# A two-layer hybrid model on one core: how the feed-forward beside the selective scan applies silu

## The chip, the cores and the metric

The kernel runs on one core of a Trainium2 chip. The metric is the time of one execution in device microseconds, lower is better. The engines are TensorE (PE; its weight loads are listed apart as PEld), VectorE (DVE), ScalarE (ACT), GpSimd (POOL) and the DMA queue that SyncE (SP) feeds. Each engine works through its own list in order; semaphores order the engines against each other.

## The reference, cut to what matters

Activations are [2, 512, 512] in float32. Eight residual steps follow each other, each on a layer-normed input. Steps 2 and 4 are the same feed-forward, step 3 is a selective scan; the change touches where these meet.

```python
def _L0_ffn_ref(hidden_states, w_gate, b_gate, w_up, b_up, w_down, b_down):   # INTER = 1376
    gate = jax.nn.silu(jnp.einsum('bsh,ih->bsi', hidden_states, w_gate) + b_gate)
    up = jnp.einsum('bsh,ih->bsi', hidden_states, w_up) + b_up
    return jnp.einsum('bsi,hi->bsh', gate * up, w_down) + b_down

# in the scan, for d = 1024 channels and 16 states, over 512 positions
    dA = jnp.exp(dt_t[..., None] * A)
    state = state * dA + (dt_t * u_t)[..., None] * B_t[:, None, :]
    y = jnp.einsum('bdn,bn->bd', state, C_t)

x = x + _L0_attn_a_ref(_layernorm(x), ...)
x = x + _L0_ffn_ref(_layernorm(x), ...)
x = x + _L0_attn_b_ref(_layernorm(x), ...)      # the scan
x = x + _L0_ffn_ref(_layernorm(x), ...)
```

Attention, a low-rank expert layer twice and a gated layer that keeps the larger half follow in the second layer.

## The kernel before, in words

The two batches are staggered: `schedule()` writes one list of items, and each engine walks it. While batch 0 is in its scan, batch 1 is in its first feed-forward; while batch 1 is in its scan, batch 0 is in its second. So there are two scan stretches, at about 540 to 830 us and 953 to 1248 us of the span, and each has a feed-forward beside it.

**The scan.** A scan is 64 groups: 4 pairs of channel tiles (`j`) by 16 states (`g`). Group n passes through all engines:

- ScalarE makes the decays of the pair (`decays`, L1435: two Exp of 128x512 into a ring of three slots).
- VectorE multiplies in the inputs (`inputs`, L1841, 128x1024) and runs the recurrence (`tensor_tensor_scan`, L1867, 128x1026).
- TensorE turns the states, two position tiles at a time, into PSUM bank 5 (`states_turned(0)` and `states_turned(1)`, four transposes of L761 each). Bank 5 is a single buffer: the second half waits until ScalarE has drained the first, and the next group's first half until ScalarE has drained the second.
- ScalarE drains each half with two Copies that scale by C (`states_kept`, L1420), and TensorE sums the result over states into banks 6 and 7 (`outputs`, L1027).

On ScalarE, iteration n keeps group n - 2: Copies of its first half, one decay of group n + 1, Copies of its second half, the other decay. On TensorE, group n is: first half turned, outputs of the group before, a piece of the feed-forward (six matmuls of L747), second half turned, outputs. VectorE may be up to two groups ahead of TensorE, because the states have three slots (`G_RING`). Once per pair some groups carry more: the time steps of the next pair (on ScalarE Abs and Exp at g = 3 and 4, two Ln at g = 6, L1411; on VectorE, two pairs of instructions at g = 7 to 10, the later pair L1819 and L1820; on TensorE two more matmuls at g = 0 and 1), the inputs of the pair (g = 15) and the skip connection (g = 1).

**The feed-forward beside it.** The inner width is 11 tiles of 128 ("units" k = 0 to 10). Units 2 to 10 are spread over the scan by `ff_beside` and `FF_GROUPS = 6`: one unit takes six groups, a piece in each (gate in two pieces, half of the down product of the unit before, up in two pieces, the other half of the down product). All gate and up products use PSUM bank 4 in turn: the up product can't begin before ScalarE has drained the gate. With unit k's gate in bank 4, ScalarE (`ff_silu`, in its iteration 2, 8, 14, ... of the scan, so while TensorE is in group 1, 7, 13, 19, 25, 31, 37, 43, 49) writes `g = ps + b_gate` by Identity (L1304) and `t = tanh(g / 2)` (L1306). VectorE (`fmul_tanh`, after the recurrence of group 3, 9, 15, ... 51) computes `(t + 1) * g` (L1776), `(up + b_up) *` that (L1778), and the high and low float32r parts of half of it (L1780, L1781) that the down product needs. silu(g) = g (1 + tanh(g/2)) / 2, so the factor one half is put into the last two.

A function of ScalarE outside the loaded table set needs an ACT_TABLE_LOAD, which is placed automatically ahead of the instruction that needs it. In the feed-forward that has no scan beside it, ScalarE applies Silu straight from PSUM (`fproj`, L1363).

Of the kernel before, what the change touches and what calls it, by code (L numbers as in the profile page):

```python
# [22 lines left out]
F32 = mybir.dt.float32  # L23
# [3 lines left out]
ALU = mybir.AluOpType  # L27
ACT = mybir.ActivationFunctionType
# [6 lines left out]
FK = -(-INTER // P)  # L35
# [32 lines left out]
FF_GROUPS, FF_FIRST, FF_AHEAD = 6, 2, 2  # L68
# [65 lines left out]
def ff_beside(n):  # L134

    k, r = n // FF_GROUPS + FF_FIRST, n % FF_GROUPS
    if k >= FK:
        return ("down", k - 1, r) if k == FK and r < 2 else None
    return [("gate", k, 0), ("gate", k, 1), ("down", k - 1, 0), ("up", k, 0), ("up", k, 1), ("down", k - 1, 1)][r]
# [115 lines left out]
a_scores a_max a_max_split a_max_turned a_max_rows a_max_in_0 a_max_in_1 a_ones_in a_scores_T a_exp a_values a_quad_kept a_quad_turned a_normed o_turned o_hi o_lo a_out  # L255
f_gate f_up f_tanh f_gated f_mul f_split f_acc
m_proj m_pad_zero m_pad m_conv m_silu m_ssm m_ssm_kept m_rms_in m_rms_sqrt m_rows m_turned m_rows_kept m_bc_out m_bc_in_0 m_bc_in_1 m_bc_in_2 m_bc_in_3
# [21 lines left out]
def hybrid_layers(nc, x_d, units_d, const_d, small_d, bdown_d, out_d):  # L279
# [18 lines left out]
    with ExitStack() as ctx:  # L298
# [3 lines left out]
        s = {n: ctx.enter_context(nc.semaphore(n)) for n in SEMS}  # L302
# [147 lines left out]
        def col(name, lo=0, hi=None):  # L450
            a, b = (CONST if name in CONST else SMALL)[name]
            t = const if name in CONST else small
            return t[:, a + lo:(a + hi if hi is not None else b)]
# [13 lines left out]
        def counting(eng, step=None):  # L467
# [26 lines left out]
            def reuse(name, sem, depth=1, step=1):  # L494

                uses[name] = uses.get(name, 0) + 1
                if uses[name] > depth:
                    eng.wait_ge(sem, step * (uses[name] - depth))

            def f_reuse():  # L500

                uses["f"] = uses.get("f", 0) + 1
                if uses["f"] > 2:
                    eng.wait_ge(s["unit_used"], down_units[uses["f"] - 3] + 1)
# [9 lines left out]

            return dict(did=did, go=go, own=own, need=need, reuse=reuse, f_reuse=f_reuse, skip_f=skip_f, f_done=f_done)

# [750 lines left out]
        def _(act):  # L1267
# [32 lines left out]
            def ff_silu(k, bank=4):  # L1300

                need(s["f_gate"])
                reuse("f_g", s["f_mul"])
                did(A(f_g[:, :], ps[:, bank], ACT.Identity, bias=col("b_gate", k, k + 1)), s["f_gated"])  # L1304
                c["f_done"]()
                go(A(f_s[:, :], f_g[:, :], ACT.Tanh, scale=0.5), s["f_tanh"])  # L1306
                c["skip_f"]()

            def attn_maxima(b, k):
# [81 lines left out]
            def scan(b, j, g):  # L1391
# [66 lines left out]
                if place == 4 and k + FF_FIRST < FK:  # L1458
                    ff_silu(k + FF_FIRST)
                if g == 6 and later:  # L1460
# [163 lines left out]
        def _(dve):  # L1624
            c = counting(dve, s["dve_step"])
            did, go, need, reuse = c["did"], c["go"], c["need"], c["reuse"]
            V = nc.vector
# [145 lines left out]
            def fmul_tanh(k, bank=4):  # L1773
                need(s["f_gated"])
                need(s["f_tanh"])
                did(V.scalar_tensor_tensor(f_g[:, :], f_s[:, :], 1.0, f_g[:, :], ALU.add, ALU.mult))  # L1776
                need(s["f_up"])
                did(V.scalar_tensor_tensor(f_s[:, :], ps[:, bank], col("b_up", k, k + 1), f_g[:, :], ALU.add, ALU.mult), s["f_mul"])  # L1778
                c["f_reuse"]()
                did(V.tensor_scalar(f_hi[:, k % 2], f_s[:, :], 0.5, None, ALU.mult))  # L1780
                did(V.scalar_tensor_tensor(f_lo[:, k % 2], f_s[:, :], 0.5, f_hi[:, k % 2].bitcast(F32), ALU.mult, ALU.subtract), s["f_split"])  # L1781

            def mproj(b, i):
# [24 lines left out]
            def scan(b, j, g):  # L1808
# [64 lines left out]
                if place == FF_GROUPS - 1 and k + FF_FIRST < FK:  # L1873
                    fmul_tanh(k + FF_FIRST)
                if g == PER_PAIR - 1:
# [385 lines left out]
```

## Time and profile before

| | us |
|---|---|
| three timed runs | 2687.49, 2699.69, 2702.78 (median 2699.69) |
| the profiled execution | 2675.79 |
| its span, first to last instruction | 2674.0 |
| busy in the span: PE, PEld, DVE, ACT, POOL | 2307.4, 1749.1, 1966.1, 1487.1, 952.8 |

The profiled execution is a single one and lies 24 us below the median of the timed runs. Busy shares are averages over stages with different limits; the two scans are read by themselves. Group numbers n of the first scan (0 to 63) are used for places: group 5 starts on TensorE at 568.25 us, group 25 at 660.59 us.

### The profile page before, as it was taken

How to read it: one execution, taken by the hardware profiler on the slowest of the kernel's cores; microseconds unless marked ns; L12 is line 12 of the kernel's file. 1: busy time of each engine (PE TensorE's matmuls, PEld its weight loads, DVE VectorE, ACT ScalarE, POOL GpSimd, SP SyncE). 2: the span in 40 equal slices, each digit the busy share in tenths (PEclk: the TensorE clock that was granted, in tenths of full speed). 3: DMA queues.
4: the chain of work that ended last, by engine and by line, in shares of the span. 5: the costliest groups of instructions: out<-in, count | busy, mean ns of one | idle time of the engine just before them, and what ended most of it. 6: DMA issues, size and time to landing. Idle time of an engine off the chain costs nothing.

```text
span 2674.0 us, 35779 instructions
## 1 busy us (share of the span) xinstructions
PE 2307.4 (86%) x12152; PEld 1749.1 (65%) x12152; DVE 1966.1 (74%) x3049; ACT 1487.1 (56%) x3000; POOL 952.8 (36%) x872
## 2 busy tenths in 40 slices
PE   5999989878778878777996999998899999988677
PEld 4345367656656656665775788876688887866556
DVE  4845843699998679999536778874778785299996
ACT  1652730478764377766112666662566665488941
POOL 3031156200043300023665476754556755521110
PEclk8996999989999989999998999999899999999889
DMA  6342257131111132110331011112111211210000
GB/s 221 74 136 72 65 169 229 63 123 56 56 44 40 52 142 63 57 44 28 83 107 51 25 60 48 56 48 60 36 48 44 60 43 59 76 38 17 13 1 32
DMA packets 95515, 182.93 MB, mean 68 GB/s; under 512 B 10376, under 2 KB 11016, under 8 KB 94184
## 3 DMA queue, kind: packets, MB, share of 16 engines
q1 hardware_dynamic: 95336, 180.65, 22.4%
q8 instruction: 99, 1.62, 0.2%
q14 instruction: 80, 0.66, 0.1%
HBM read 150.27 MB, written 29.95 MB: 67 GB/s over the span
## 4 chain that ended last, share of the span: by engine, by line
PE 57%; DVE 24%; issue 9%; ACT 6%; DMA 2%; POOL 1%; SPq 1%; DVEq 0%; ACTq 0%; POOLq 0%
PE ps L747 48%; PE ps L761 6%; DVE m L1841 3%; PE ps L908 2%; DVE m L1867 2%; DVE f_lo L1634 2%; DVE k_low L2057 1%; DMA stack_scratch<-a 1%; DVE tables L2057 1%; ACT tables L1420 1%; PE ps L1027 1%; DVE k_rows L2064 1%; DVE f_hi L1633 1%; DVE hT_lo L1662 1%; DVE k_rows L2067 1%
## 5 line engine op out<-in xcount | busy, mean ns | idle before, releaser
L685 POOL TENSOR_SCALAR w_hi<-w_in 128x512 fp32r<-128x512 f32 x351 | 252.0, 718 | 1202.3 <-DMA w_in<-units 615.5
L686 POOL TENSOR_TENSOR w_lo<-w_in,w_hi 128x512 fp32r<-128x512 f32 x351 | 481.7, 1372 | 29.3
L747 PE MATMUL ps<-hT_hi,w_lo 128*128 128x512 f32 x864 | 363.1, 420 | 27.5 <-DVE loose L1761 8.2
L747 PE MATMUL ps<-hT_hi,w_hi 128*128 128x512 f32 x864 | 345.8, 400 | 0.0
L747 PE MATMUL ps<-hT_lo,w_hi 128*128 128x512 f32 x864 | 345.1, 399 | 0.0
L1867 DVE TENSOR_TENSOR_SCAN m<-m,m 128x1026 f32<-128x1026 f32 x128 | 303.2, 2369 | 6.2 <-ACT m L1435 0.3
L1420 ACT ACTIVATE tables<-ps,m 128x256 f32<-128x256 f32 x512 | 214.0, 469 | 139.3 <-PE ps L761 128.4
L761 PE MATMUL ps<-tables,m 128*128 128x128 f32 x1024 | 168.0, 288 | 136.3 <-DVE m L1867 64.4
L761 PEld LDWEIGHTS ps<-tables,m 128*128 128x128 f32 x1024 | 119.4, 145 | 198.7 <-ACT tables L1420 123.4
L747 PEld LDWEIGHTS ps<-hT_hi,w_lo 128*128 128x128 f32 x864 | 167.9, 194 | 70.2 <-issue 14.0
L747 PE MATMUL ps<-g,g 128*128 128x128 f32 (+3 forms) x704 | 173.2, 394 | 37.2 <-ACT g L1497 14.8
L747 PEld LDWEIGHTS ps<-hT_hi,w_hi 128*128 128x128 f32 x864 | 166.9, 193 | 38.1
L747 PEld LDWEIGHTS ps<-hT_lo,w_hi 128*128 128x128 f32 x864 | 168.1, 195 | 29.9
L747 PEld LDWEIGHTS ps<-g,g 128*128 128x128 f32 x704 | 121.2, 192 | 99.2 <-issue 60.4
L1435 ACT ACTIVATE m<-m_rows,negA 128x512 f32<-128x512 f32 x256 | 183.9, 722 | 2.8 <-DVE m L1851 2.5
L747 PE MATMUL ps<-w_hi,g 128*128 128x512 f32 x512 | 175.7, 406 | 2.8 <-DVE g L1956 2.8
L1677 DVE TENSOR_REDUCE a<-ps 128x2 f32<-128x1024 f32 x128 | 151.7, 1222 | 34.0 <-PE ps L747 32.8
L1027 PE MATMUL ps<-tables 128*128 128x128 f32 x1024 | 161.1, 280 | 2.9 <-DVE m L1831 1.2
L1510 ACT ACTIVATE g<-ps 128x256 f32<-128x256 f32 (+2 forms) x192 | 89.9, 487 | 130.0 <-PE ps L761 129.9
L1841 DVE TENSOR_TENSOR m<-m,m 128x1024 f32<-128x1024 f32 x128 | 160.7, 1256 | 1.5 <-PE ps L761 1.5
L1345 ACT ACTIVATE a<-ps 128x512 f32<-128x512 f32 x256 | 134.4, 602 | 45.5 <-PE ps L747 45.2
L1637 DVE TENSOR_TENSOR x_sb<-x_sb,ps 128x512 f32<-128x512 f32 x120 | 80.9, 683 | 101.5 <-PE ps L747 100.9
(266 smaller groups left out, 5244.7 us busy)
## 6 DMA issues: line engine op xcount, KB each, us to landing
w_in<-units SPq DMA_DIRECT2D x362, 256.0 KB, 2.7
w_hi<-halves_scratch SPq DMA_DIRECT2D x57, 256.0 KB, 2.7
w_lo<-halves_scratch SPq DMA_DIRECT2D x57, 256.0 KB, 3.2
stack_scratch<-a SPq DMA_DIRECT2D x48, 256.0 KB
a<-stack_scratch SPq DMA_DIRECT2D x64, 192.0 KB, 4.3
m<-bc_scratch SPq DMA_DIRECT2D x8, 1024.0 KB, 8.0
halves_scratch<-w_hi SPq DMA_DIRECT2D x29, 256.0 KB, 3.3
halves_scratch<-w_lo SPq DMA_DIRECT2D x29, 256.0 KB, 3.5
```

The lines of the kernel that those rows point to most:

```text
L685: c["did"](nc.gpsimd.tensor_scalar(w_hi[:, r], w, 1.0, 1.0, ALU.mult, ALU.mult), s["unit_hi"])
L686: c["did"](nc.gpsimd.tensor_tensor(w_lo[:, r], w, w_hi[:, r].bitcast(F32), ALU.subtract), s["unit_split"])
L747: ins = T.matmul(out, lhsT, rhs, start=start, stop=stop)
L761: ins = T.transpose(out, in_, ident)
L1027: ins = T.matmul(ps[:, 6 + r, t * P:(t + 1) * P], m_hT[:, t, r * P:(r + 1) * P], ident, start=(g, t) == (0, 0), stop=(g, t) == (N_ST - 1, ...
L1345: go(A(a_pT[:, kT % 2 * 4 + pair * 2 + h], ps[:, a_bank["head", b, kT, 2 * pair + h]], ACT.Exp, scale=A_DK ** -0.5), s["a_exp"])
L1420: go(A(m_hT[:, t], ps[:, 5, t % 2 * 2 * P:(t % 2 + 1) * 2 * P], ACT.Copy, scale=m_C[:, t, st:st + 1]), s["m_hT_kept"])
L1435: go(A(m_dA[:, n % DA_RING * NG + r, 1:SEG], m_dt[:, tile % 4], ACT.Exp, scale=negA[:, tile * N_ST + st:tile * N_ST + st + 1]), s["m_dA"])
L1510: go(A(g_pT[:, 0:t + 1, t * P:(t + 1) * P], ps[:, 4 + t % 2, 0:(t + 1) * P].rearrange("p (a c) -> p a c", c=P), ACT.Copy), s["g_pT_act"])
L1677: go(V.reduce_max(top[:, :, pair * TT + r], ps[:, pair * 2:pair * 2 + 2], AX.X), s["a_max"])
L1841: go(V.tensor_tensor(m_st[:, slot:slot + NG, 1:SEG], m_dtx, m_bc[:, g].unsqueeze(1).broadcast_to([P, NG, L]), ALU.mult), s["m_u"])
L1867: V.tensor_tensor_scan(states, m_dA[:, dA:dA + NG].rearrange("p a t -> p (a t)"), states, 0.0, ALU.mult, ALU.add)\
```

## The change: silu by its own function

In the two scans, and nowhere else:

- ScalarE applies Silu with the gate's bias straight from bank 4 (`ff_gate`), in place of Identity and Tanh, at the same place of its list. A new step `ff_high`, four iterations later (iterations 6, 12, ... 54), copies the product's high part.
- VectorE multiplies up product and gate at the same place as before (`fmul_whole`, one instruction), and two groups later (after the recurrence of group 5, 11, ... 53) subtracts the high part to make the low part (`flow`, one instruction).
- The last unit's two down pieces move from groups 52 and 53 to groups 55 and 56.
- The semaphore f_tanh becomes f_second. It tells VectorE in the scan that the high part is there, and in the attention stage, which keeps Identity and Tanh, that Tanh is done. `latest` waits for the newest product.

```diff
--- before.py
+++ after.py
@@ -135,7 +135,7 @@

     k, r = n // FF_GROUPS + FF_FIRST, n % FF_GROUPS
     if k >= FK:
-        return ("down", k - 1, r) if k == FK and r < 2 else None
+        return ("down", k - 1, r - 3) if k == FK and r in (3, 4) else None
     return [("gate", k, 0), ("gate", k, 1), ("down", k - 1, 0), ("up", k, 0), ("up", k, 1), ("down", k - 1, 1)][r]


@@ -253,7 +253,7 @@
 ln_stat ln_sqrt ln_rows ln_turned ln_hi ln_lo
 a_proj a_hi a_lo a_stack_out_0 a_stack_out_1 a_stack_in_0 a_stack_in_1 a_stack_in_2 a_stack_in_3 a_v a_v_kept a_ones a_kept_ones
 a_scores a_max a_max_split a_max_turned a_max_rows a_max_in_0 a_max_in_1 a_ones_in a_scores_T a_exp a_values a_quad_kept a_quad_turned a_normed o_turned o_hi o_lo a_out
-f_gate f_up f_tanh f_gated f_mul f_split f_acc
+f_gate f_up f_gated f_second f_mul f_split f_acc
 m_proj m_pad_zero m_pad m_conv m_silu m_ssm m_ssm_kept m_rms_in m_rms_sqrt m_rows m_turned m_rows_kept m_bc_out m_bc_in_0 m_bc_in_1 m_bc_in_2 m_bc_in_3
 m_dt_pre m_dt_exp m_dt_ln m_dt_clip m_dt_sub m_dt m_st_zero m_dA m_u m_h m_hT m_hT_kept m_y m_y_kept
 g_v g_v_kept g_k g_q g_swap g_cos g_rot g_roped g_q_high g_k_split g_q_split g_scores g_shift g_exp g_inv g_p g_turned g_pT_act g_pT_dve
@@ -497,6 +497,10 @@
                 if uses[name] > depth:
                     eng.wait_ge(sem, step * (uses[name] - depth))

+            def latest(name, sem):
+
+                eng.wait_ge(sem, uses[name])
+
             def f_reuse():

                 uses["f"] = uses.get("f", 0) + 1
@@ -512,7 +516,7 @@
                 if uses.get("f", 0):
                     eng.wait_ge(s["f_split"], uses["f"])

-            return dict(did=did, go=go, own=own, need=need, reuse=reuse, f_reuse=f_reuse, skip_f=skip_f, f_done=f_done)
+            return dict(did=did, go=go, own=own, need=need, reuse=reuse, latest=latest, f_reuse=f_reuse, skip_f=skip_f, f_done=f_done)

         a_bank = attn_places()
         for b in range(B):
@@ -1303,8 +1307,20 @@
                 reuse("f_g", s["f_mul"])
                 did(A(f_g[:, :], ps[:, bank], ACT.Identity, bias=col("b_gate", k, k + 1)), s["f_gated"])
                 c["f_done"]()
-                go(A(f_s[:, :], f_g[:, :], ACT.Tanh, scale=0.5), s["f_tanh"])
+                go(A(f_s[:, :], f_g[:, :], ACT.Tanh, scale=0.5), s["f_second"])
                 c["skip_f"]()
+
+            def ff_gate(k):
+
+                need(s["f_gate"])
+                reuse("f_g", s["f_mul"])
+                go(A(f_g[:, :], ps[:, 4], ACT.Silu, bias=col("b_gate", k, k + 1)), s["f_gated"])
+
+            def ff_high(k):
+
+                c["latest"]("f_g", s["f_mul"])
+                c["f_reuse"]()
+                go(A(f_hi[:, k % 2], f_s[:, :], ACT.Copy), s["f_second"])

             def attn_maxima(b, k):
                 j = k // TT - 1
@@ -1456,7 +1472,9 @@
                     decays(n + 1, r)
                 k, place = divmod(local + FF_AHEAD, FF_GROUPS)
                 if place == 4 and k + FF_FIRST < FK:
-                    ff_silu(k + FF_FIRST)
+                    ff_gate(k + FF_FIRST)
+                if place == 2 and 0 < k <= FK - FF_FIRST:
+                    ff_high(k - 1 + FF_FIRST)
                 if g == 6 and later:
                     time_steps_2()
                 if local == GROUPS - 1:
@@ -1772,13 +1790,23 @@

             def fmul_tanh(k, bank=4):
                 need(s["f_gated"])
-                need(s["f_tanh"])
+                need(s["f_second"])
                 did(V.scalar_tensor_tensor(f_g[:, :], f_s[:, :], 1.0, f_g[:, :], ALU.add, ALU.mult))
                 need(s["f_up"])
                 did(V.scalar_tensor_tensor(f_s[:, :], ps[:, bank], col("b_up", k, k + 1), f_g[:, :], ALU.add, ALU.mult), s["f_mul"])
                 c["f_reuse"]()
                 did(V.tensor_scalar(f_hi[:, k % 2], f_s[:, :], 0.5, None, ALU.mult))
                 did(V.scalar_tensor_tensor(f_lo[:, k % 2], f_s[:, :], 0.5, f_hi[:, k % 2].bitcast(F32), ALU.mult, ALU.subtract), s["f_split"])
+
+            def fmul_whole(k):
+                need(s["f_gated"])
+                need(s["f_up"])
+                go(V.scalar_tensor_tensor(f_s[:, :], ps[:, 4], col("b_up", k, k + 1), f_g[:, :], ALU.add, ALU.mult), s["f_mul"])
+
+            def flow(k):
+                need(s["f_second"])
+                c["f_reuse"]()
+                go(V.tensor_tensor(f_lo[:, k % 2], f_s[:, :], f_hi[:, k % 2].bitcast(F32), ALU.subtract), s["f_split"])

             def mproj(b, i):
                 if i == 0:
@@ -1871,7 +1899,9 @@
                     inputs(after // PER_PAIR, after % PER_PAIR)
                 k, place = divmod(local + FF_AHEAD, FF_GROUPS)
                 if place == FF_GROUPS - 1 and k + FF_FIRST < FK:
-                    fmul_tanh(k + FF_FIRST)
+                    fmul_whole(k + FF_FIRST)
+                if place == 1 and 0 < k <= FK - FF_FIRST:
+                    flow(k - 1 + FF_FIRST)
                 if g == PER_PAIR - 1:
                     held.append(b * (DT // 2) + j)
                     if j + 1 == DT // 2:
```

## Rows read from the trace of the kernel before

**Rows 1.** Windows: length, busy PE, PEld, DVE, ACT, POOL (instructions), PE clock, DMA share, GB/s.
```profile
540.00:740.00 200.00, 160.21 (x938) 125.42 (x939) 184.24 (x145) 154.47 (x301) 0.96 (x2) 0.95 0.21 72
953.00:1155.00 202.00, 158.61 (x932) 123.84 (x932) 185.59 (x148) 154.68 (x302) 0.00 (x0) 0.96 0.23 77
568.25:574.81 6.56, 3.58 (x23) 2.73 (x23) 6.36 (x5) 6.50 (x11) 0.00 (x0) 1.00 0.28 94
574.81:578.68 3.87, 3.38 (x23) 2.82 (x23) 3.77 (x5) 2.90 (x7) 0.00 (x0) 1.00 0.27 93
592.21:597.42 5.21, 4.93 (x22) 4.05 (x23) 5.14 (x4) 2.34 (x6) 0.00 (x0) 0.67 0.49 175
647.45:652.88 5.43, 4.94 (x22) 4.02 (x22) 5.33 (x5) 2.89 (x7) 0.00 (x0) 0.69 0.45 126
656.74:660.59 3.85, 3.36 (x22) 2.81 (x22) 3.78 (x4) 2.90 (x7) 0.00 (x0) 1.00 0.37 106
660.59:664.86 4.27, 3.59 (x22) 2.84 (x23) 4.20 (x4) 4.00 (x9) 0.00 (x0) 1.00 0.08 31
```

**Rows 2.** The chain that ended last, first scan up to 740 us, by line.
```profile
by line: issue 20.7%; PE ps L747 20.3%; PE ps L761 12.5%; DVE m L1841 10.2%; ACT tables L1420 6.6%; PE ps L1027 6.0%; DVE m L1867 5.6%; DVE tables L1819 2.1%; DVE m_rows L1820 2.1%; ACT m_rows L1401 2.1%; DVE tables L1814 1.8%; ACT m L1435 
```

**Rows 3.** The same chain from 740 us to the scan's end.
```profile
by line: issue 41.1%; DVE m L1841 29.8%; DVE m L1867 15.3%; PE ps L761 2.1%; DVE m L1831 1.7%; DVE loose L1778 1.7%; DVE f_lo L1781 1.5%; PE ps L747 1.5%; PE ps L1027 1.4%; DVE m L1823 1.3%; DVE loose L1776 1.3%; ACT tables L1420 1.3%; DVE 
```

**Rows 4.** Waits, 545 to 740 us: total us, times, longest.
```profile
DVE loose L1778 <- PE ps L747: 9.4, 3, 4.2
PE ps L761 <- DVE m L1867: 7.7, 6, 2.1
```

**Rows 5.** The same waits, 545 to 712 us (groups 1 to 37).
```profile
PE ps L761 <- DVE m L1867: 3.4, 3, 2.1
```

**Rows 6.** The same waits, 740 to 832 us.
```profile
PE ps L761 <- DVE m L1867: 17.2, 13, 2.3
```

**Rows 7.** VectorE's timeline: start, length, line, tiles; groups 24 to 29.
```profile
659.42 0.69 DVE L1819 TENSOR_TENSOR tables<-w_in,tables 128x512 f32<-128x512 f32 x1
...
667.65 0.68 DVE L1776 SCALAR_TENSOR_TENSOR loose<-loose 128x512 f32<-128x512 f32 x1
668.37 0.75 DVE L1778 SCALAR_TENSOR_TENSOR loose<-ps,tables,loose 128x512 f32<-128x512 f32 x1
...
670.35 2.29 DVE L1867 TENSOR_TENSOR_SCAN m<-m,m 128x1026 f32<-128x1026 f32 x1
...
673.79 2.29 DVE L1867 TENSOR_TENSOR_SCAN m<-m,m 128x1026 f32<-128x1026 f32 x1
```

**Rows 8.** TensorE's timeline, group 25 and the turn behind it.
```profile
660.59 0.66 PE L761 MATMUL ps<-tables,m 128*128 128x128 f32 x4 [0.49 <-ACT tables L1420]
...
661.87 0.47 PE L747 MATMUL ps<-hT_hi,w_lo 128*128 128x512 f32 x1 [0.18 <-ACT loose L1304]
...
664.86 0.66 PE L761 MATMUL ps<-tables,m 128*128 128x128 f32 x4 [0.49 <-ACT tables L1420]
```

**Rows 9.** ScalarE's timeline in group 25.
```profile
661.04 0.69 ACT L1304 ACTIVATE loose<-ps,tables 128x512 f32<-128x512 f32 x1
661.76 0.63 ACT L1306 ACTIVATE loose<-loose 128x512 f32<-128x512 f32 x1
662.30 0.82 ACT L1420 ACTIVATE tables<-ps,m 128x256 f32<-128x256 f32 x2
```

**Rows 10.** ScalarE's timeline in group 5, where Ln runs.
```profile
568.82 1.28 ACT L1411 ACT_TABLE_LOAD   x1
570.12 1.15 ACT L1411 ACTIVATE w_in<-w_in 128x512 f32<-128x512 f32 x2
...
572.01 1.28 ACT L1435 ACT_TABLE_LOAD   x1
```

**Rows 11.** ScalarE's timeline ahead of the second scan.
```profile
938.32 0.69 ACT L1363 ACTIVATE loose<-ps,tables 128x512 f32<-128x512 f32 x1
939.03 1.28 ACT L1275 ACT_TABLE_LOAD   x1
```

## The prediction on record

> **What bounds the kernel now.** I read the busy shares by stretch first, then the chain that ended last, the waits, and single groups on three timelines. In the first scan up to 740 us VectorE is busy 184 of 200 us, ScalarE 154, TensorE 160 [rows 1]. By that alone VectorE is the bound. The chain says otherwise: up to 740 us it runs mostly through TensorE's matmuls and turns, with ScalarE's Copies (L1420) between them, and the recurrence and its inputs hold under a fifth [rows 2]. After 740 us it is VectorE, with inputs and recurrence together at 45% [rows 3]. The waits agree. In the first part VectorE stood 9.4 us, in three places, for an up product, and TensorE waited 7.7 us for a recurrence [rows 4]; in the second part that wait is 17.2 us in 13 places [rows 6].
>
> So there are two cycles of nearly the same length. One is VectorE: a recurrence every 3.44 us, and once in six groups a feed-forward block of 2.70 us, 667.65 to 670.35 [rows 7]; six groups take at most 23.3 us. The other is a ring of TensorE and ScalarE: turn half a group, drain it, turn the other half, drain it. It takes 3.85 us in a plain group and 4.27 in one with a gate [rows 1]; six take 23.5. In the gate group the up product waits until Identity has drained bank 4, 0.18 us beyond its turn [rows 8], and Identity and Tanh delay the first Copies [rows 9]. VectorE may run two groups ahead, so whichever cycle is longer sets the pace.
>
> **What leaves VectorE.** Four instructions become two. The block of 2.70 us becomes one multiplication (0.75, as L1778) and, two groups later, one subtraction (taken as the 0.69 of L1819, two tensors of the same shape) [rows 7]; with a gap of 0.03 each that is 1.50. VectorE saves 1.2 us a unit, 21.6 over 18 units, where it sets the pace.
>
> **What comes to ScalarE.** Identity and Tanh go, 0.69 and 0.63 [rows 9]; Silu comes (0.69, same shape, bias and source [rows 11]), and a Copy of the high part. No row has that Copy. I take Tanh's 0.63, which also goes from SBUF to SBUF, between the bounds 0.41 (one of the two smaller Copies that take 0.82 [rows 9]) and Identity's 0.69. That is small. The loads are not. Exp and Silu don't share a table set here: the first Exp behind a Silu has a load of 1.28 [rows 11], while Tanh between the decays has none [rows 9]. So every gate costs one load ahead of Silu and one ahead of the next Exp: 18 a scan, less one where group 37's Ln follows Silu and the Exp behind it reloads in any case. 34 loads by 1.28 are 43.6 us of ScalarE.
>
> **What a gate group becomes.** The trace has the pattern already. In group 5 ScalarE runs a load, two Ln (1.15 together), the Copies of the first half, a load, a decay [rows 10], and the ring takes 6.56 us [rows 1]. Silu is 0.46 shorter than the two Ln, so a gate group takes 6.10. TensorE alone would be done sooner: on group 5's times Silu ends at 570.81, the up piece starts 0.14 later, and from there to the next group's first turn are 2.99 [rows 8], which is 573.94, against 574.35 by ScalarE. So it is 1.83 over today's 4.27.
>
> The Trainium skill (ScalarE: Activation LUTs, section What ACT_TABLE_LOAD costs) puts a switch at 1283 ns for the load and about 1380 ns for a drain. The row agrees with the first and not with the second: Ln starts 0.02 after its load ends [rows 10]. By the page, the 13 loads of a scan that lie in the ring's slow part would each be 1.36 dearer, and the sum below 35 us larger.
>
> **The sum for one scan.**
> (1) Gates in groups 7, 13, 19, 25 and 31 cost 1.83 each, 9.15. In group 1 the load and Silu replace Identity and Tanh (+0.75) and an Exp of the time steps reloads (+1.3): 2.05. Together 11.2.
> (2) Group 37 has its Exp reload today; Silu and its load in place of Identity and Tanh add 0.7 (1.28 + 0.69 - 1.32, rounded up for the start).
> (3) The low part. ScalarE's Copy sits where Identity sits, 0.45 after the group's first turn [rows 8, 9], and its signal is there at about 1.2. ScalarE idles 0.95 of 3.85 in a plain group [rows 1], which hides it, except in group 5, ahead of Ln: +0.6. VectorE waits for it, and what stands behind that wait is the next recurrence: it starts 1.95 after that turn and ends 2.29 later, so the next group is turned after about 4.27 instead of 3.85. That is 0.4 in each of groups 11, 29 and 35. In group 23 two time-step instructions of 0.69 [rows 7] follow the subtraction: 1.9. In group 17 TensorE's time-step matmuls cover it. Together 3.7.
> (4) Given back: before group 38 the ring waits in three places for a recurrence, 3.4 us [rows 5], where it would wait 0.49 each for ScalarE anyway [rows 8]; that slack of 1.9 takes up delay. The group behind the longest of these waits ran at a granted clock of 0.67 and took 5.21; without the wait I take 3.85, 1.4 less [rows 1]. Together -3.3.
> (5) From group 38 on VectorE sets the pace. In group 39 the part of the block behind the up product is 1.98, 668.37 to 670.35 [rows 7], and becomes 0.78: -1.2. Groups 45 and 51 save 1.2 each, less a wait for the high part that I put at 0.4, as in item 3: -1.6. The subtraction in group 41 adds 0.8, and late up products behind the gates of 43 and 49 I put at 0.5. Together -1.5. The gates themselves hide there behind the 17.2 us that TensorE waits for recurrences [rows 6], and so do the down pieces that move to groups 55 and 56; without that cover a piece is at most six matmuls of 0.47 [rows 8], 2.8 us.
>
> 11.2 + 0.7 + 3.7 - 3.3 - 1.5 = 10.8 us. The second scan is built alike and its first part has the same shares [rows 1]: 21.6 for both, so 22. The profiled execution goes from 2675.79 to about 2698. It lies 24 us under the median of the timed runs; on that median, 2699.69, I predict 2722 us, 0.8% slower.
>
> **The rivals.**
> *VectorE's relief decides (faster).* VectorE is busy 92% of the first part [rows 1], and its block stands on the chain of the second [rows 3]. If a gate group had 1.8 us to spare, the 1.2 us a unit would count in full: 2699.7 - 21.6 = 2678. Against it: the ring is the longer cycle today, 23.5 to 23.3, and becomes 5 x 3.85 + 6.10 + 0.4 = 25.8 against VectorE's 22.1. It decides only from a gate group under about 4.4 us. Chance 0.10.
> *The loads are hidden (no change).* ScalarE idles 45 of 200 us [rows 1], and a scan's 17 loads are 22. But the idle time lies in pieces under 1 us, one a group, and a load comes whole and in order. About 2700, from 2690 to 2710. Chance 0.18.
> *The stops lower TensorE's clock.* Behind one group with Ln, where TensorE had stood twice for ScalarE, the granted clock was 0.69, between the levels 1.2 and 2.4 GHz, and the group took 5.43 us; behind group 5, with the same stops, it was 1.00 and 3.87 [rows 1]. Should it follow the gates of groups 7, 13, 19, 25 and 31 each time, that is 1.58 by 5 by 2, 16 us more: 2738. Silu's stop is the shorter one, so I take this as the lesser case. Chance 0.16.
> *A switch holds ScalarE for twice its row*, as a drain behind each load would: another 1.28 for each of 13 loads a scan, 33 us more: 2755. Against it stands the 0.02 between load and Ln [rows 10]. Chance 0.04. The page named above says it with its own figure.
> My forecast, 2710 to 2735, has 0.52. That one table set serves Silu and Exp, and no load comes, is excluded by [rows 11].
>
> **How the numbers follow.** A measurement of this kernel tells about 0.5%, 13.5 us, from no change. Slower by more than that: the clock case, the double load and nearly nine tenths of the forecast, 0.66. Within: most of the hidden case and the forecast's lower end, 0.24. Faster: 0.10. The range 2690 to 2745 takes in the hidden case, the forecast and the clock case, and leaves out VectorE's relief and the double load. The forecast's own 2710 to 2735 comes from items 3 to 5, each uncertain by about its half in both scans, and the Copy's bounds.
>
> **What would show it.** ScalarE: 34 more loads in the two scans, 18 of them ahead of Silu, each 1.28. Gate groups take about 6.1 us from first turn to first turn. VectorE's busy time falls by about 21 us, and its waits grow by more. Group 38 is turned about 12 us later in its scan than now, and the scan ends 11 later. I am wrong if gate groups take 4.3 us, if VectorE waits less than today, or if the part after group 38 changes by more than 3 us.

## The result, and the profile after

The changed kernel took 2728.05 us (median of four runs) where the kernel before took 2700.62 beside it (four runs): a ratio of 1.0114, 95% interval 1.0084 to 1.0145. A second set of runs gave 1.0129 (1.0100 to 1.0159), 2726.47 against 2691.80. By the medians it is slower by 27.4 and 34.7 us; 2722 were predicted, 22 us more than before. The profiled execution took 2719.48 us with a span of 2717.7, against 2675.79 and 2674.0.

Most of it lies in the two scans. Two windows from the first turn of group 0 to the last turn of group 63 show this, first of the kernel before, then of the changed one (columns as in rows 1):

```profile
542.97:829.41 286.44, 223.49 (x1348) 177.42 (x1349) 268.19 (x195) 213.18 (x424) 27.45 (x14) 0.96 0.16 53
958.56:1245.69 287.13, 222.64 (x1348) 176.52 (x1348) 268.14 (x195) 213.06 (x424) 27.51 (x14) 0.96 0.17 55
```

```profile
542.14:846.16 304.02, 228.61 (x1349) 181.47 (x1349) 257.71 (x177) 234.31 (x441) 25.06 (x14) 0.94 0.15 50
975.61:1279.72 304.11, 228.59 (x1348) 181.44 (x1348) 257.44 (x177) 234.29 (x441) 25.35 (x14) 0.94 0.16 52
...
```

The scans are 17.6 and 17.0 us longer, 34.6 together, of the 43.7 by which the spans differ. The part behind the second scan is 9.7 us longer too, with the same instructions: it took 1428.3 us in the one trace of the kernel before and 1436.5 to 1442.4 in all thirteen others, so that trace was a quick one, and a difference to it may be some us too large. In the scans VectorE is busy 21.2 us less, ScalarE 42.4 us more. And one number stands out that the sum of the prediction did not have: TensorE is busy 11.1 us more with the same instructions, and its granted clock is 0.94 instead of 0.96. Outside the scans the instructions are the same, but executions differ there: in the fourteen traces of this case the first scan begins between 535.8 and 554.9 us. So scans are compared below by their own length.

ScalarE's groups of the changed kernel (line, operation, tiles, count; busy us, mean ns; idle time before). L1451 is the decay, L1317 Silu, L1323 the high part, L1421 the Exp of the time steps:

```profile
L1451 ACT ACT_TABLE_LOAD x20 | 25.7, 1283 | 0.4
L1317 ACT ACT_TABLE_LOAD x18 | 23.1, 1283 | 0.3
L1317 ACT ACTIVATE loose<-ps,tables 128x512 f32<-128x512 f32 x18 | 12.4, 687 | 0.2
L1323 ACT ACTIVATE f_hi<-loose 128x512 fp32r<-128x512 f32 x18 | 11.3, 626 | 0.0
L1421 ACT ACT_TABLE_LOAD x2 | 2.6, 1283 | 0.0
```

The decays had 6 loads before, Silu in the scans and the time steps' Exp none: 34 more, as counted ahead. Silu takes 687 ns (0.69 taken), the high part 626 (0.63 taken). On VectorE the two instructions that are left wait, for the up product (L751) and for the high part (L1323):

```profile
L1804 DVE SCALAR_TENSOR_TENSOR loose<-ps,tables,loose 128x512 f32<-128x512 f32 x18 | 13.5, 748 | 24.9 <-PE ps L751 24.8
L1809 DVE TENSOR_TENSOR f_lo<-loose,f_hi 128x512 fp32r<-128x512 f32 x18 | 13.2, 736 | 35.8 <-ACT f_hi L1323 35.8
```

A gate group from TensorE's side (group 19, answering to [rows 8]) and from ScalarE's (answering to [rows 9]):

```profile
639.24 0.65 PE L765 MATMUL ps<-tables,m 128*128 128x128 f32 x4 [0.49 <-ACT tables L1436]
...
641.94 0.47 PE L751 MATMUL ps<-hT_hi,w_lo 128*128 128x512 f32 x1 [1.61 <-ACT loose L1317]
...
645.35 0.66 PE L765 MATMUL ps<-tables,m 128*128 128x128 f32 x4 [0.90 <-ACT tables L1436]
```

```profile
639.82 1.28 ACT L1317 ACT_TABLE_LOAD   x1
641.11 0.69 ACT L1317 ACTIVATE loose<-ps,tables 128x512 f32<-128x512 f32 x1
641.70 0.83 ACT L1436 ACTIVATE tables<-ps,m 128x256 f32<-128x256 f32 x2
642.55 1.28 ACT L1451 ACT_TABLE_LOAD   x1
643.85 0.72 ACT L1451 ACTIVATE m<-m_rows,negA 128x512 f32<-128x512 f32 x1
```

The up product now waits 1.61 us for Silu where it waited 0.18 for Identity, the Exp load stands between the Copies of the two halves, and the group takes 6.11 us instead of 4.28. But gates are not the only long groups. The windows of groups 5 to 8, 10, 17, 18 and 22 to 24 (answering to the single groups of [rows 1]; the clock is the third figure from the end):

```profile
568.90:575.98 7.08, 3.58 (x22) 2.73 (x22) 5.76 (x6) 7.02 (x12) 0.00 (x0) 1.00 0.24 87
575.98:581.43 5.45, 4.95 (x23) 4.11 (x23) 5.35 (x5) 2.91 (x7) 0.00 (x0) 0.69 0.32 99
581.43:587.54 6.11, 3.59 (x23) 2.84 (x23) 5.91 (x6) 6.05 (x10) 0.00 (x0) 1.00 0.00 0
587.54:591.39 3.85, 3.36 (x22) 2.81 (x22) 2.10 (x3) 2.90 (x7) 0.00 (x0) 1.00 0.02 4
...
595.25:599.10 3.85, 3.36 (x23) 2.81 (x23) 3.82 (x3) 2.91 (x7) 0.00 (x0) 1.00 0.38 112
...
627.01:634.24 7.23, 6.37 (x24) 4.28 (x24) 7.17 (x5) 4.75 (x10) 0.00 (x0) 0.76 0.02 8
634.24:639.24 5.00, 4.51 (x18) 3.58 (x18) 3.18 (x2) 3.48 (x8) 0.00 (x0) 0.66 0.31 105
...
655.75:662.07 6.32, 6.17 (x23) 5.16 (x23) 0.99 (x1) 2.91 (x7) 0.00 (x0) 0.53 0.45 136
662.07:667.67 5.60, 3.36 (x22) 2.84 (x23) 4.42 (x5) 3.87 (x8) 0.00 (x0) 1.00 0.09 34
667.67:673.09 5.42, 4.92 (x23) 4.03 (x23) 5.22 (x5) 2.35 (x6) 0.00 (x0) 0.69 0.30 97
...
```

Group 8, behind a gate, runs at the full clock in 3.85 us, and so do the groups behind the next three gates. Group 10 is cured, as item 4 said: 3.85 where it took 5.21. But groups 6, 17, 18, 22 and 24 run partly or nearly wholly at the lower level, 1.2 GHz, and take 6.7 us more than before (5.45, 7.23, 5.00, 6.32 and 5.42 against 3.87, 5.91, 3.64, 5.43 and 3.85); in the second scan 8.3 us more. Up to the turn of group 38 the first scan has lost 18.1 us, the second 17.5; without these five groups it would be 11.4 and 9.3, where the prediction had 12.3 (its items 1 to 4).

### The profile page after: what moved, and what is told of

Its sections match the earlier page's. It is cut to its first block, busy times and chain, and to the rows that moved or that the text cites. A ratio compares the mean times of both kernels' runs of the same rounds, so it can differ in the third digit from the quotient of the medians.

```text
span 2717.7 us, 35745 instructions
## 1 busy us (share of the span) xinstructions
PE 2326.9 (86%) x12152; PEld 1767.6 (65%) x12152; DVE 1948.4 (72%) x3013; ACT 1531.4 (56%) x3034; POOL 951.1 (35%) x872
## 4 chain that ended last, share of the span: by engine, by line
PE 59%; DVE 21%; ACT 8%; issue 8%; DMA 1%; POOL 1%; SPq 0%; DVEq 0%; ACTq 0%; POOLq 0%
PE ps L751 49%; PE ps L765 7%; PE ps L912 2%; ACT tables L1436 2%; DVE m L1895 2%; DVE m L1869 2%; PE ps L1031 2%; DVE f_lo L1652 2%; DVE k_low L2087 1%; DVE tables L2087 1%; DMA stack_scratch<-a 1%; DVE k_rows L2094 1%; DVE f_hi L1651 1%; ACT m L1451 1%; DVE hT_lo L1680 1%
## 5 line engine op out<-in xcount | busy, mean ns | idle before, releaser
L751 PE MATMUL ps<-hT_hi,w_lo 128*128 128x512 f32 x864 | 363.4, 421 | 43.8 <-ACT loose L1317 19.6
L751 PE MATMUL ps<-hT_hi,w_hi 128*128 128x512 f32 x864 | 345.6, 400 | 0.0
L751 PE MATMUL ps<-hT_lo,w_hi 128*128 128x512 f32 x864 | 345.3, 400 | 0.0
L751 PEld LDWEIGHTS ps<-hT_hi,w_lo 128*128 128x128 f32 x864 | 167.8, 194 | 86.7 <-issue 32.3
L751 PE MATMUL ps<-g,g 128*128 128x128 f32 (+3 forms) x704 | 173.2, 394 | 37.9 <-ACT g L1515 14.8
L751 PEld LDWEIGHTS ps<-hT_hi,w_hi 128*128 128x128 f32 x864 | 167.1, 193 | 38.4
L751 PEld LDWEIGHTS ps<-hT_lo,w_hi 128*128 128x128 f32 x864 | 168.0, 194 | 29.8
L751 PEld LDWEIGHTS ps<-g,g 128*128 128x128 f32 x704 | 121.3, 192 | 99.8 <-issue 60.6
L1451 ACT ACTIVATE m<-m_rows,negA 128x512 f32<-128x512 f32 x256 | 184.0, 722 | 3.0 <-DVE m L1879 2.5
L751 PE MATMUL ps<-w_hi,g 128*128 128x512 f32 x512 | 175.7, 406 | 2.8 <-DVE g L1986 2.8
L1869 DVE TENSOR_TENSOR m<-m,m 128x1024 f32<-128x1024 f32 x128 | 158.8, 1241 | 11.5 <-PE ps L765 11.4
```

What stands on the lines that cost most here:

```text
L751: ins = T.matmul(out, lhsT, rhs, start=start, stop=stop)
L1451: go(A(m_dA[:, n % DA_RING * NG + r, 1:SEG], m_dt[:, tile % 4], ACT.Exp, scale=negA[:, tile * N_ST + st:tile * N_ST + st + 1]), s["m_dA"])
L1869: go(V.tensor_tensor(m_st[:, slot:slot + NG, 1:SEG], m_dtx, m_bc[:, g].unsqueeze(1).broadcast_to([P, NG, L]), ALU.mult), s["m_u"])
```

## The experiments

All times are ratios to the kernel before, run beside it on the same chip. "Scans" is the change of the two scans' lengths together, in the one profiled execution.

| kernel | ratio (95%) | scans, us |
|---|---|---|
| changed kernel, two sets | 1.0114 (1.0084 to 1.0145), 1.0129 (1.0100 to 1.0159) | +34.6, +30.1 |
| Tanh gate, no loads | 1.0011 (0.9982 to 1.0040) | +0.2 |
| before, loads added | 1.0152 (1.0095 to 1.0209) | +43.1 |
| Silu, both parts on VectorE | 1.0080 (1.0051 to 1.0109) | +21.7 |
| only the high part moved, two sets | 1.0080 (1.0052 to 1.0108), 1.0066 (1.0044 to 1.0089) | +10.6, +12.8 |
| changed, filler matmuls | 1.0145 (1.0116 to 1.0173) | +35.2 |
| changed, high part earlier | 1.0051 (1.0028 to 1.0073) | +18.7 |
| the same, Silu's load in a wait | 1.0011 (0.9984 to 1.0039) | +7.8 |
| before, Identity earlier | 0.9992 (0.9966 to 1.0018) | +3.7 |
| only the high part moved, earlier | 1.0003 (0.9981 to 1.0025) | -4.7 |
| spread: both of the last two | 0.9959 (0.9939 to 0.9979) | -10.7 |

**The loads, taken away and added alone.** The first theory was that the loads are the cost and the rest small. Three kernels test it, and a fourth moves only the high part.

```diff
-                go(A(f_g[:, :], ps[:, 4], ACT.Silu, bias=col("b_gate", k, k + 1)), s["f_gated"])
+                go(A(f_g[:, :], ps[:, 4], ACT.Tanh, bias=col("b_gate", k, k + 1)), s["f_gated"])
```

> The changed kernel with one word changed: the gate is Tanh, a function that stands in the same table as Exp, so the 34 further table loads go and everything else of the change stays (silu is left out, the gate is a plain tanh). Theory (the loads behind the gate are the cost, and the lower clock in five groups comes with them): the gate groups go from 6.10 us to about 3.9 to 4.3, the group that holds the wait for the high part stays as it is (+1.7 us in group 23, +0.3 in three others), and the time is 2690 to 2708 us, within 0.3% of before. Rival (the wait of the low part for the high part, and what it pushes back on VectorE, is the cost): 2722 to 2730 us, as the changed kernel.

Measured: 2689.08 against 2686.74 us, 1.0011. Group 7 takes 4.27 us, group 23 still 5.61.

```diff
                     ff_silu(k + FF_FIRST)
+                    ready(ACT.Silu)
```

> The kernel before with nothing of the change but its table loads: behind each feed-forward Tanh of the scans stands a Silu over one column, so the loads of Silu's and then of Exp's table are both added at the place where the change has one or both of them. Theory (loads): two loads of 1.28 us stand between the gate group's Tanh and its decay, so five or six gate groups of a scan grow by 2.5 us or more, the time is 2725 to 2745 us. Rival (the wait for the high part): no such wait is added, 2700 to 2706 us.

Measured: 2732.33 us, 1.0152. Both loads stand in the gate group, ahead of the one-column Silu (L1275) and of the decay (L1435); the group (here group 7) takes 7.00 us, 2.73 more than before. ScalarE's timeline there:

```profile
577.17 1.28 ACT L1275 ACT_TABLE_LOAD   x1
578.46 0.20 ACT L1275 ACTIVATE spare<-eps 128x1 f32<-128x1 f32 x1
...
579.55 1.28 ACT L1435 ACT_TABLE_LOAD   x1
```

```diff
                 go(A(f_g[:, :], ps[:, 4], ACT.Silu, ...), s["f_gated"])
+                c["skip_f"]()
...
-                    ff_high(k - 1 + FF_FIRST)
...
-                    flow(k - 1 + FF_FIRST)
...
                 did(V.scalar_tensor_tensor(f_s[:, :], ps[:, 4], ..., f_g[:, :], ALU.add, ALU.mult), s["f_mul"])
+                c["f_reuse"]()
+                split(f_hi[:, k % 2], f_lo[:, k % 2], f_s[:, :], s["f_split"])
```

> The changed kernel with the high part back on VectorE, straight behind the up product and ahead of the low part: Silu and its loads stay on ScalarE, the hand-over of the high part between the two engines goes. Theory (loads): 2714 to 2726 us, slower than before by 0.5% or more. Rival (the hand-over): 2698 to 2706 us.

Measured: 2710.78 us, 1.0080. In this set before stood at 2686.74, where the expectations took about 2700; so 24 us slower, in the theory's part, and a third short of the changed kernel's loss.

```diff
-                go(A(f_g[:, :], ps[:, 4], ACT.Silu, bias=col("b_gate", k, k + 1)), s["f_gated"])
+                did(A(f_g[:, :], ps[:, 4], ACT.Identity, bias=col("b_gate", k, k + 1)), s["f_gated"])
+                c["f_done"]()
+                go(A(f_s[:, :], f_g[:, :], ACT.Tanh, scale=0.5), s["f_second"])
```

> The changed kernel with the gate of before: ScalarE makes Identity and Tanh, VectorE multiplies them, and only the high part moves to ScalarE, with the low part behind it on VectorE; no table load is added. Theory (loads): 2700 to 2710 us, the 3 to 4 us a scan of the late high part being all that stays. Rival (the hand-over): 2720 to 2730 us.

(The factor 0.5 and VectorE's product of Tanh and Identity come back with them.) Measured: 2712.13 us, 1.0080, 25 us slower: the rival's figure. So the first theory fell in part. The loads cost, alone and inside the change, and they go when Tanh takes Silu's place. But a kernel without one added load loses as much time as the one with all of them and no high part on ScalarE (both 1.0080; in the traced scans it is half, 10.6 us against 21.7). The kernel with the Tanh gate didn't show it in its time, though it has the same late high part; it also has one instruction less a unit on ScalarE and one less on VectorE than this one. Its groups 23 and 24 of the first scan are long all the same (5.61 and 5.08 us against 3.86 and 3.85 before), and others make up for it: 9 and 10 (3.86 and 3.85 against 5.42 and 5.21) and 37 (7.13 against 7.80). New theory: the high part, made on ScalarE in the iteration in which VectorE wants it, has a price of its own, and a larger one than item 3's.

**Is the lower clock a part of it, and where from?** The changed kernel again, and the changed kernel with TensorE kept at work in the gate's stop:

> The changed kernel itself once more, for a second trace and a time beside the next three. Theory (two parts: waits of the gate groups and of the late high part, 11 to 12 us a scan; and TensorE's own instructions taking longer at the lower clock, 5 to 6 us a scan): slower than before by 1.0 to 1.4%, TensorE's busy time within a scan 227 to 230 us again (223 before), its long groups at 6, 17, 18, 22 and 24 again. Rival (the longer groups were the chance of one execution): other groups are long, TensorE's busy time in a scan back to 222 to 225 us, about 0.8% slower.

Measured: 2726.47 against 2691.80 us, 1.0129. TensorE is busy 231.7 and 231.1 us in the scans. Groups 6, 22 and 24 of the first scan are long again (6.25, 6.31 and 5.41 us, clocks 0.59, 0.55 and 0.68), 17 and 18 are not (5.91 and 3.64); in the second scan 6, 17, 18 and 22 are long and 24 is not.

All fourteen traces, two scans each, sort these places. Group 6 is longer than 5 us in 11 of the 12 scans with the high part late, and in 1 of 14 without (the kernel with Silu's load in a wait is left out, as that load stands in group 6). Group 22 is longer than 5 us in 11 of the 12 scans with the Silu gate, and in 1 of 14 with no added loads (with the loads alone, in 1 of 2). Groups 17 and 18 go with neither: they take 7.06 and 5.00 us in the first scan of the spread kernel too, which is the fastest. So the lower clock of group 6 goes with the late high part, and that of group 22 with Silu. This is a count over kernels that differ in more than one thing; no run changes the clock alone.

```diff
                 if part == 0:
+                    if kind == "up" and k >= FF_FIRST:
+                        for _ in range(6):
+                            T.matmul(ps[0:32, 0, 0:P], zeros[:, :], ident, start=False, stop=False)
                     claim(4, s["f_gated" if kind == "gate" else "f_mul"])
```

> The changed kernel with six small matmuls on TensorE ahead of each wait for Silu in the scans (weights of zeros, 32 columns of them, 128 columns moved, added to a sum that is running anyway), some 1.3 us of work in the 1.6 us in which TensorE waits there. Theory (the idle time behind the gate is what the later, slower groups follow from): the gate groups stay at 6.1 us, groups 17, 18, 22 and 24 come back to 5.9, 3.6, 5.4 and 3.9 us, the busy time of the scan's other matmuls falls by 4 to 6 us a scan, and the time is 6 to 12 us less than the changed kernel's. Rival (the clock falls for another reason, or small matmuls do not count): the same groups long, within 4 us of the changed kernel.

Measured: 2731.84 us, 1.0145: no gain. The filler fits into the wait (TensorE's timeline, group 7; each matmul shows as two), and these are the windows of the two scans for all of TensorE, then for the filler's line alone:

```profile
584.61 1.50 PE L999 MATMUL ps<-tables,zeros 128*32 128x128 f32 x12
```

```profile
544.26:850.45 306.19, 245.73 (x1456) 195.61 (x1456) 256.51 (x177) 234.33 (x441) 26.38 (x14) 0.93 0.15 50
978.02:1280.62 302.60, 240.25 (x1457) 191.46 (x1457) 256.45 (x177) 234.43 (x441) 27.47 (x14) 0.95 0.16 52
```

```profile
544.26:850.45 306.19, 14.52 (x108) 11.75 (x108) 0.93 0.15 50
978.02:1280.62 302.60, 14.43 (x108) 11.65 (x108) 0.95 0.16 52
```

Without the filler TensorE is busy 231.2 and 225.8 us, 457.0 together, as the changed kernel's 457.2; groups 17, 18, 22 and 24 take 7.26, 5.00, 6.32 and 5.41 us in the first scan, 7.27, 3.64, 5.46 and 4.73 in the second. So filling the gate's stop with these matmuls does not bring the clock back. Other fillers, and other stops, were not tried.

**The late high part.** In four kernels it stands one iteration earlier.

```diff
-                if place == 2 and 0 < k <= FK - FF_FIRST:
+                if place == 1 and 0 < k <= FK - FF_FIRST:
                     ff_high(k - 1 + FF_FIRST)
```

> The changed kernel with the high part one iteration earlier on ScalarE, so that VectorE's low part does not wait for it. Theory (the hand-over is a cost of its own, 5 us a scan as the kernel with only the high part moved showed): group 23 from 5.6 back to 3.9 us, groups 11, 29 and 35 from 4.15 to 3.85, and 6 to 10 us less than the changed kernel. Rival (the loads are all, and the hand-over only moves waits that come anyway, as with the Tanh gate): within 3 us of the changed kernel.

Measured: 2707.70 us, 1.0051, against 1.0129 for the changed kernel in the same set: 0.78% of 2691.80, 21 us (the medians are 18.8 apart, the traced scans 11.4 and 15.9). The theory's sign holds, and the size is more than it said. The same edit on the kernel that has no added loads, with that kernel beside it:

> The gate of before (Identity and Tanh, both where they stood), the high part on ScalarE one iteration ahead of the low part; no table load is added. Against the kernel with only the high part moved, which has it in the low part's own iteration, only that place differs. Theory (the late high part is a cost of its own, direct waits of 3 us a scan and the lower clock that comes with them): 12 to 24 us less than that kernel, 0.1 to 0.5% faster than before, as the spread kernel. Rival (ScalarE's further 0.63 us a unit is the cost of that kernel): within 5 us of it, 0.5% or more slower than before.

> The kernel with only the high part moved, once more, as the other half of the pair on this chip: 0.5 to 1.1% slower than before if its first time stands.

Measured: 2692.17 us, 1.0003, and 2709.12 us, 1.0066; the difference is 0.63%, 17 us, and 17.5 in the traced scans. The late high part alone costs that. The second half of the theory missed: the early kernel is no faster than before. How it does is seen in the first scan, groups 6 and 23 to 25, in windows. With the high part in the low part's iteration:

```profile
570.79:576.68 5.89, 5.40 (x23) 4.47 (x23) 5.79 (x5) 2.90 (x7) 0.00 (x0) 0.63 0.28 92
...
649.91:655.51 5.60, 3.36 (x22) 2.83 (x23) 4.43 (x5) 3.87 (x8) 0.00 (x0) 1.00 0.34 116
655.51:660.25 4.74, 3.34 (x22) 2.81 (x23) 4.54 (x5) 3.25 (x7) 0.00 (x0) 1.00 0.34 111
660.25:665.15 4.90, 3.32 (x22) 2.81 (x23) 4.80 (x5) 3.65 (x8) 0.00 (x0) 1.00 0.01 3
```

and one iteration earlier:

```profile
584.71:588.58 3.87, 3.38 (x22) 2.82 (x22) 3.77 (x4) 2.90 (x7) 0.00 (x0) 1.00 0.34 111
...
659.68:663.53 3.85, 3.36 (x23) 2.81 (x23) 3.78 (x4) 2.90 (x7) 0.00 (x0) 1.00 0.45 163
663.53:667.39 3.86, 3.37 (x22) 2.80 (x22) 3.69 (x4) 2.90 (x7) 0.00 (x0) 1.00 0.37 112
667.39:671.67 4.28, 3.59 (x23) 2.84 (x23) 4.21 (x4) 4.00 (x9) 0.00 (x0) 1.00 0.08 25
```

VectorE's timeline in these groups, late first, with the low part at L1813 and the recurrences at L1899:

```profile
651.01 0.69 DVE L1813 SCALAR_TENSOR_TENSOR f_lo<-loose,f_hi 128x512 fp32r<-128x512 f32 x1 [3.96 <-ACT f_hi L1325]
...
653.07 2.30 DVE L1899 TENSOR_TENSOR_SCAN m<-m,m 128x1026 f32<-128x1026 f32 x1
...
657.81 2.29 DVE L1899 TENSOR_TENSOR_SCAN m<-m,m 128x1026 f32<-128x1026 f32 x1
...
662.71 2.29 DVE L1899 TENSOR_TENSOR_SCAN m<-m,m 128x1026 f32<-128x1026 f32 x1
```

then earlier:

```profile
658.99 2.29 DVE L1899 TENSOR_TENSOR_SCAN m<-m,m 128x1026 f32<-128x1026 f32 x1
...
663.73 2.30 DVE L1899 TENSOR_TENSOR_SCAN m<-m,m 128x1026 f32<-128x1026 f32 x1
...
668.63 2.29 DVE L1899 TENSOR_TENSOR_SCAN m<-m,m 128x1026 f32<-128x1026 f32 x1
```

The recurrences come at the same distances in both kernels, 4.74 and 4.90 us, since VectorE has time steps to do there. Early, VectorE is ahead and TensorE does not feel it: 3.85, 3.86, 4.28. Late, VectorE has stood 3.96 us for the high part and its lead is gone; TensorE then turns the groups at VectorE's distances, 5.60, 4.74, 4.90. TensorE's waits at the ends of groups 24 and 25, with the late part:

```profile
660.25 0.63 PE L765 MATMUL ps<-tables,m 128*128 128x128 f32 x4 [1.40 <-DVE m L1899]
665.15 0.63 PE L765 MATMUL ps<-tables,m 128*128 128x128 f32 x4 [1.58 <-DVE m L1899]
```

And of these two kernels only the late one has the lower clock in group 6, in both scans (5.89 and 6.02 us against 3.87 and 3.86). Group by group, the late kernel's scans are 10.1 and 7.3 us longer: 3.2 in each are the direct waits (groups 5, 11, 23, 29 and 35), 3.0 and 3.3 the groups where TensorE then waits for a recurrence (15, 24, 25, 27 and 30), 2.0 and 2.2 group 6. Most of the rest is group 18, slow in one scan of either kernel (+1.3 and -1.4).

**What the loads cost once that is gone.** Silu's load is put into ScalarE's wait, with the early high part kept:

```diff
                 for r in range(2):
+                    if gated and r:
+                        decays(n + 1, 1)
+                        ready(ACT.Silu)
                     if local >= 2:
                         states_kept(n - 2, 2 * r)
                         states_kept(n - 2, 2 * r + 1)
-                    decays(n + 1, r)
+                    if not (gated and r):
+                        decays(n + 1, r)
```

> The changed kernel with the high part one iteration earlier and, in the gate's iteration, another order on ScalarE: the second decay goes ahead of the second half of the states, and Silu's table is loaded there by a one-column Silu, in the 1.5 us in which ScalarE waits for TensorE; both loads of a unit stay. Theory (a load costs what it delays, and nothing in a wait): gate groups 4.6 to 5.1 instead of 6.10 us, 10 to 14 us less than the kernel with the high part earlier alone, which is 2692 to 2702 us where before has 2692. Rival (each load costs its 1.28 us and more wherever it stands): within 4 us of the kernel with the high part earlier alone, 0.4 to 0.6% slower than before.

Measured: 2698.55 against 2694.36 us, 1.0011, no longer to be told from before. The time is the theory's (11 us shorter scans than without the edit), its places are not. Windows of group 12, which now holds Silu's load, and of the gate group 13:

```profile
606.27:611.46 5.19, 3.37 (x22) 2.80 (x23) 5.12 (x4) 4.99 (x10) 0.00 (x0) 1.00 0.29 101
611.46:615.80 4.34, 3.36 (x22) 2.81 (x22) 4.17 (x4) 4.14 (x8) 0.00 (x0) 1.00 0.00 0
```

Together 9.53 us, against 8.14 before and 9.94 in the changed kernel (3.83 and 6.11). So the load sits mostly on the path again, one group ahead, and the ring gains 0.4 us a gate, some 4 us in ten gates. Group 37 with the one ahead gains 0.7 in each scan. A further 3.5 us is no gain of the edit: in the trace without it three gate groups of the first scan took 7.28 us, at a clock of 0.77, instead of 6.11. What is left, some 2 us, has no one cause.

**A version that beats both.** No loads, the gate's bank drained earlier and the high part early, as a diff to the kernel with only the high part moved (`ff_gate` is left with Identity alone, `ff_tanh` has the Tanh):

```diff
-                if place == 4 and k + FF_FIRST < FK:
+                if place == 3 and k + FF_FIRST < FK:
                     ff_gate(k + FF_FIRST)
-                if place == 2 and 0 < k <= FK - FF_FIRST:
+                if place == 4 and k + FF_FIRST < FK:
+                    ff_tanh(k + FF_FIRST)
+                if place == 1 and 0 < k <= FK - FF_FIRST:
                     ff_high(k - 1 + FF_FIRST)
```

> No table load is added: Identity and Tanh as before, Identity one iteration earlier so that the bank of the gate is free when TensorE wants it, the high part on ScalarE one iteration ahead of the low part. Theory (loads and hand-over are the whole loss, and both are gone): gate groups 3.85 instead of 4.27 us, faster than before by 0 to 10 us. Rival (ScalarE's further 0.63 us a unit, 33 units, lies on the path): slower than before by 8 to 20 us, as the kernel with only the high part moved.

Measured: 2679.61 against 2691.80 us, 0.9959 (0.9939 to 0.9979): 11 us faster than before (the scans hold 18 units, not the rival's 33), and the scans agree, 282.70 and 280.19 us:

```profile
547.21:829.91 282.70, 221.72 (x1348) 177.43 (x1348) 262.88 (x186) 215.74 (x433) 25.68 (x14) 0.96 0.17 54
959.62:1239.81 280.19, 220.64 (x1349) 176.23 (x1349) 262.83 (x186) 215.15 (x432) 25.80 (x14) 0.96 0.18 58
```

The early Identity alone, on the kernel before:

```diff
+                if place == 3 and k + FF_FIRST < FK:
+                    ff_identity(k + FF_FIRST)
                 if place == 4 and k + FF_FIRST < FK:
-                    ff_silu(k + FF_FIRST)
+                    ff_tanh(k + FF_FIRST)
```

> The kernel before with one edit: Identity of the gate one iteration earlier on ScalarE, Tanh where it was; the high and low parts stay on VectorE. Theory (what made the spread kernel faster is that the bank of the gate is free in time): gate groups 3.85 instead of 4.27 us, 0.42 us in five to eight groups of each scan, 4 to 8 us less than before. Rival (the gain of the spread kernel was the VectorE instruction that it saves, 0.45 us a unit): within 3 us of before.

Measured: 2693.83 against 2694.36 us, 0.9992. The gate groups do fall to 3.85 us (only 25 stays at 4.30), and the time does not move: the theory's mechanism without its gain. In the first scan groups 27 and 28 take 5.64 and 5.43 us instead of 4.08 and 3.81, the second of them at a clock of 0.69, as groups 9 and 10 did before (in the second scan group 27 took 5.64 before already). What is won at the gates is lost waiting for VectorE: at the ends of groups 9 and 27 TensorE now stands 2.65 and 2.27 us for a recurrence, where it stood 2.05 and 0.70.

```profile
593.77 0.63 PE L761 MATMUL ps<-tables,m 128*128 128x128 f32 x4 [2.65 <-DVE m L1882]
...
676.25 0.85 PE L761 MATMUL ps<-tables,m 128*128 128x128 f32 x4 [2.27 <-DVE m L1882]
```

In the spread kernel, whose VectorE has one instruction less a unit, these groups take 3.86 and 4.13 us. Neither half of the spread kernel gains alone: the two cycles that the prediction named are so near each other that both have to get shorter.

## Why the prediction was right, and which term was mis-sized

The predicted time, 2722 us, and the sign held. Its steps:

- *What bounds the kernel* and *what leaves VectorE*: right. VectorE is busy 21.2 us less in the scans (21 predicted), and the kernel is slower. (The 4.4 us below which the first rival has VectorE decide doesn't follow from the two cycles: five plain groups and one of 4.4 are 23.7, still above VectorE's 22.1.)
- *The loads*: right, 34, and each 1283 ns. The Trainium skill (ScalarE: Activation LUTs, section What ACT_TABLE_LOAD costs) adds a drain of about 1380 ns to a switch; Silu starts 0.01 us after its load ends and the decay 0.02 after its own, so the trace does not show it, and that rival is out.
- *Item 1*: the gate groups 7, 13, 19 and 25 take 6.10 to 6.11 us, 6.10 predicted; group 31 takes 5.14, but with group 30 it costs 1.8, as predicted. Group 1 and what is ahead of it cost 1.5 in the first scan and 2.1 in the second, 2.05 predicted. *Item 2*: group 37 +0.76, 0.7 predicted. *Item 4*: groups 9 and 10 give back 2.9 and 2.8, of 3.3.
- *Item 5*: the part from group 38 on gave back 0.5 us in each scan, not 1.5; within the 3 us that were set as the test.
- *Item 3 is the term that was mis-sized.* It priced the late high part at 3.7 us a scan, 7.4 in both. The direct waits are as it said: +0.52 in group 5, 0.3 in each of 11, 29 and 35, and 1.74 in group 23, 3.2 together. But taking the lateness away is worth 17 us where there are no loads and 21 us where there are. Two things were left out. The wait uses up VectorE's lead, so that the time-step groups behind it run at VectorE's distance; in the changed kernel this shows less, as the gate of group 25 lasts longer anyway. And in the changed kernel groups 6 and 24 run at the lower clock with it. Against the kernel with the high part earlier, group 6 is 1.6 us longer in each scan, 24 another 1.6 and 30 0.9: with the direct waits 7.3 us a scan, twice the item.
- With the late part gone, the rest of the sum comes near: 10.8 less 3.7 is 7.1 a scan, 14.2 in both, and the changed kernel with the high part earlier measures 0.51%, 13.7 us (18.7 in its traced scans, with the three gate groups of 7.28). That the total came near is in part luck. A scan's sum said 10.8 us and the trace has 17.6 and 17.0. Of what is missing, item 3 is 3.6 us a scan; groups 17, 18 and 22 at the lower clock are another 3.6 in the first scan and 5.1 in the second, which the sum has nowhere, and the smaller errors go the other way. The range was wide enough to hold all of this.
- *The clock rival* named the right kind of loss in the wrong places. Behind the gates of groups 7, 13, 19 and 25 the next group ran at 1.00 in 3.84 to 3.86 us. The clock fell at groups 6, 22 and 24 in the first scan of both traces, and TensorE's same instructions took 11.1 and 16.7 us more in the two, near the rival's 16. This overlaps with item 3 and is not added to it. What makes the clock fall at those places is not settled: the stop of the gate with a filler in it changed nothing.
- *VectorE's relief decides* and *the loads are hidden* did not come true. A load placed into a wait on purpose still showed with most of its length.

## What to carry to other kernels

When a step moves to another engine, place it so that the consumer never waits, and count what the consumer loses by waiting: its lead over the others, not only the wait. A function outside the loaded table set costs two loads each time it stands between functions of another set; compare it with a form that stays in the set. And judge such a change by the length of the stage itself, since the same code outside it differed by more between executions than many changes are worth.

## What the runs showed of the hardware that was not expected

A slower group is not where the stop is. The gate stops TensorE for 1.61 and 0.90 us and the next group runs at a clock of 1.00; groups 22 and 24 ran at 0.53 and 0.69, and with 1.50 us of small matmuls in the gate's stop they were as long in the first scan (6.32 and 5.41 us). And shortening groups can move the slow ones instead of removing them: with Identity earlier the pair of groups 9 and 10 (5.42 and 5.21 us before) was slow (6.02 and 5.41), and so were 27 and 28.
